# First attention: the bursts between the heads placed anew on three engines

**Profiler page.** One profiled execution on the slowest core, in us unless ns is written; L12 is line 12 of the kernel. 1 busy time (PEld: TensorE's weight loads), 2 busy tenths in 40 slices (PEclk: granted clock), 3 DMA queues, 4 the chain that ended last, 5 costly groups with the idle time before them and its releaser, 6 DMA issues.

```text
span 1298.3 us, 33300 instructions
## 1 busy us (share of the span) xinstructions
PE 1127.0 (87%) x11462; PEld 669.0 (52%) x11462; DVE 989.6 (76%) x2827; ACT 796.9 (61%) x1440; POOL 375.9 (29%) x644
## 2 busy tenths in 40 slices
PE   1498888888888888888769999999999999999998
PEld 0234444444444444443236666666666666666676
DVE  2767887888888888876467888787888887897773
ACT  0046665666666666666647666777667677667744
POOL 5343554444445555540021011111011110011000
PEclk9999997999999999997778999999999999999999
DMA  3000000000000000000010110000000000000000
GB/s 95 5 10 15 15 17 17 17 17 17 13 17 13 17 17 17 17 11 27 5 46 1 26 26 6 20 24 24 24 19 5 24 24 24 24 11 14 18 10 17
DMA packets 50452, 24.90 MB, mean 19 GB/s; under 512 B 5984, under 2 KB 49888, under 8 KB 50400
## 3 DMA queue, kind: packets, MB, share of 16 engines
q1 hardware_dynamic: 50400, 24.21, 6.9%
HBM read 15.28 MB, written 8.39 MB: 18 GB/s over the span
## 4 chain that ended last, share of the span: by engine, by line
PE 43%; POOL 19%; ACT 17%; issue 11%; DVE 8%; ACTq 1%; POOLq 0%; DMA 0%; SPq 0%; DVEq 0%
PE bank L558 39%; ACT Kexp L1383 7%; ACT hmid L1458 4%; POOL xn L431 4%; POOL stack L461 3%; ACT prob L1361 3%; POOL sq L443 2%; DVE smax L1053 2%; PE bank L599 2%; POOL rstd L428 2%; POOL sq L445 2%; POOL stack L456 2%; ACT prob L1394 1%; POOL feat L453 1%; DVE prob L1057 1%
## 5 line engine op out<-in xcount | busy, mean ns | idle before, releaser
L975 DVE TENSOR_REDUCE rowmin<-bank 128x2 f32<-128x512 f32 x512 | 336.9, 687 | 119.0 <-PE bank L558 114.7
L1361 ACT ACTIVATE prob<-bank 128x512 f32<-128x512 f32 x512 | 301.4, 607 | 204.8 <-PE bank L558 203.8
L558 PEld LDWEIGHTS bank<-w_sb,hmid 128*128 128x128 f32 x2048 | 244.0, 192 | 24.1 <-issue 12.3
L558 PE MATMUL bank<-w_sb,hmid 128*128 128x128 f32 x2048 | 248.5, 276 | 0.2 <-issue 0.2
L1458 ACT ACTIVATE hmid<-bank,up_scale 128x512 f32<-128x512 f32 x256 | 175.9, 732 | 111.3 <-PE bank L558 111.1
L558 PE MATMUL bank<-QKT 32*128 32x256 f16 x2048 | 199.4, 285 | 31.9 <-ACT prob L1361 15.4
L1383 ACT ACTIVATE Kexp<-bank,head_bias,head_mask 128x512 f32<-128x512 f32 x256 | 187.8, 846 | 42.5 <-PE bank L558 42.5
L1266 DVE SCALAR_TENSOR_TENSOR acc<-bank,gate,acc 128x128 f32<-128x128 f32 x512 | 143.3, 342 | 72.9 <-PE bank L558 70.8
L487 POOL TENSOR_TENSOR rstd<-mv,epsilon 128x4 f32<-128x4 f32 x16 | 8.9, 553 | 503.9 <-DVE mv L1204 503.9
L558 PEld LDWEIGHTS bank<-QKT 32*128 32x128 f16 x2048 | 68.0, 94 | 155.6 <-issue 68.4
L558 PE MATMUL bank<-prob,V 128*25 128x256 f32 x2048 | 147.3, 408 | 0.0
(11 more groups left out here) (177 smaller groups left out, 1622.4 us busy)
## 6 DMA issues: line engine op xcount, KB each, us to landing
x_in<-in_L_attn_x SPq DMA_DIRECT2D x32, 128.0 KB, 2.1
z_scratch<-z_out SPq DMA_DIRECT2D x32, 128.0 KB, 1.8
xg<-in_L_attn_x SPq DMA_DIRECT2D x64, 64.0 KB, 2.0
zg<-z_scratch SPq DMA_DIRECT2D x64, 64.0 KB, 1.9
out<-acc SPq DMA_DIRECT2D x64, 64.0 KB, 1.6
QKT<-shiftT SPq DMA_DIRECT2D x128, 4.0 KB
w_sb<-in_L_ffn_w SPq DMA_DIRECT2D x1, 1024.0 KB, 6.1
wo<-in_L_attn_Wo SPq DMA_DIRECT2D x16, 4.0 KB
```

What stands on the lines that cost most here:

```text
L558: return pe.matmul(o, l, r, start=start, stop=stop, skip_group_check=True)
L975: dve.tensor_reduce(rowmin[h // 8][:, :, h % TILE_ROWS, h // TILE_ROWS % HALF], row_scores[i % 3][:].rearrange("p (s t) -> p s t", s=ST), ...
L1361: act.activation(prob[:, h % 8].rearrange("p t s -> p (t s)"), col_scores[h % 2][:], ACT.Exp, scale=exp_register).then_inc(s_exp, 1)
```

**Starting point.**

- median of 3 runs: 1299.6 us
- profiled execution: 1300.59 us, span 1298.3 us
- granted TensorE clock, mean: 0.972
- TensorE matmul busy, whole span: 1127.0 us (87%)
- VectorE, ScalarE, GpSimd busy: 989.6 (76%), 796.9 (61%), 375.9 us (29%)
- 350 to 500 us (first attention): TensorE, VectorE, ScalarE, GpSimd: 127.10, 122.80, 98.14, 75.55 us of 150; clock 1.00
- 200 to 350 us: the same: 128.33, 119.39, 94.34, 73.95 us of 150; clock 0.95

**Task.**

```python
# x: (32, 256, 128), H = 16 heads, D = 8
xn = layernorm(x)
q, k, v = split_heads(xn @ Wq), split_heads(xn @ Wk), split_heads(xn @ Wv)
qc, kc = q - q.mean(-1), k - k.mean(-1)
cov = einsum('bhsd,bhtd->bhst', qc, kc) / D
scores = cov + q_var[..., :, None] * k_var[..., None, :] / D
attn = softmax(scores, axis=-1)
first = merge_heads(einsum('bhst,bhtd->bhsd', attn, v)) @ Wo
result = xn + first + ffn(xn)      # ffn: causal attention, top-2 of 8 experts
```

**Modification.** Nothing is computed otherwise. Each table gives new places to the same bursts, and on VectorE the order within a place changes: the statistics and the second shift split now stand ahead of the place's maximum, and half 0 ahead of the first shift split. `PE_PV` moves the value products of groups 0 and 2 one head later.

```diff
--- before.py
+++ after.py
@@ -39,10 +39,10 @@
 
 
 LEAD = 4
-PE_AT = dict(half1=0, out=3, merge=5, half0=8, project=11, v=2, shift0=6, x=9, qk=11, shift1=14)
-DVE_AT = dict(half1=1, statistics=0, out=4, shift0=5, half0=9, shift1=12)
-ACT_AT = dict(copy_out=2, v=3, merged=6, shift0=7, x=10, features=12, output=13, shift1=15)
-PE_PV = (5, 9, 13, 1)
+PE_AT = dict(half1=0, out=4, merge=7, half0=9, project=11, v=2, shift0=8, x=11, qk=13, shift1=15)
+DVE_AT = dict(half1=1, statistics=0, shift1=13, out=4, half0=8, shift0=4)
+ACT_AT = dict(copy_out=2, v=4, merged=7, shift0=8, x=11, output=12, features=13, shift1=15)
+PE_PV = (6, 9, 14, 1)
 
 
 PE_G = dict(hn=0, q=2, k=4, v=12, pv=4, scores0=14, scores1=14, scores2=15, scores3=15, merge=6, out=9,
@@ -1064,19 +1064,19 @@
                 for h in range(H):
                     if h == DVE_AT["half1"] and nxt:
                         half_out(b + 1, 1 - p, 1)
+                    if h == DVE_AT["statistics"] and norm:
+                        x_statistics(b + 3, 1 - p)
+                    if h == DVE_AT["shift1"] and nxt:
+                        split_shift(b + 1, 1)
                     rows, n, q, i = leading(b, p, h)
                     if rows:
                         take_max(n, i)
-                    if h == DVE_AT["statistics"] and norm:
-                        x_statistics(b + 3, 1 - p)
                     if h == DVE_AT["out"] and prev:
                         normalise_out(b - 1)
+                    if h == DVE_AT["half0"] and prep:
+                        half_out(b + 2, p, 0)
                     if h == DVE_AT["shift0"] and nxt:
                         split_shift(b + 1, 0)
-                    if h == DVE_AT["half0"] and prep:
-                        half_out(b + 2, p, 0)
-                    if h == DVE_AT["shift1"] and nxt:
-                        split_shift(b + 1, 1)
                     first_head(b, h)
 
             def first_head(b, h):
```

**After the run.** New time over old: 0.9383, so faster.

The kernel after takes 1218.0 us (median of 4 runs, 1216.8 to 1226.7) against 1300.1 us before (1299.3 to 1301.7): ratio 0.9383, 95% interval 0.9345 to 0.9421. It is 82 us faster; the forecast was 30 us, and its range (1252 to 1296 us) does not hold the time. Executions of one kernel can fall into a slower state with a lower granted clock; where a kernel shows both, its shortest time is the one compared.

A forecast was written before the change was run, and what follows sets the result against it. TensorE and VectorE, coupled by three row-score banks, were taken to bound the first attention's step. Saved 1.3 + 0.3 + 0.2, given back 0.8, net about 1.0 us over some 30 sequences: 1299.6 - 30, say 1270 us, range 1252 to 1296.

The forecast's parts named there:

- The merge transposes' wait for VectorE's normalised output (o_nat), 1.3 us, goes: First attention's steady step: merge transposes at head 7, behind group 0's value burst, no longer wait for o_nat; 1.3 us saved.
- TensorE's wait for ScalarE's copy of the attention output (oT), 0.3 us, goes: Steady step: output transposes stand a head later, so the oT wait goes; 0.3 us saved per sequence.
- The x transposes no longer wait for GpSimd's xn, 0.2 us: Steady step: x transposes, now at head 11, stop waiting for GpSimd's xn; 0.2 us saved per sequence.
- VectorE's idle 1.11 us ahead of one maximum spreads: Maximum at 317.68: splitting the operand projection from the x transposes spreads VectorE's 1.11 us idle ahead of it.
- VectorE idles 0.4 us ahead of the half-0 evacuation, 0.6 us ahead of a later maximum: Half-0 transposes at head 9, read at head 8: some 0.4 us idle; group 2's value burst behind projection: about 0.6.
- 0.8 us of the 1.8 us are given back, where the next maximum sets the pace: Steady step: 0.8 us of the savings given back per sequence where the next maximum sets the pace; net about 1.0.
- the row pass of a head waits for the maximum two heads back: First attention: the three row-score banks couple TensorE and VectorE at two heads' distance, with 16 maxima of 0.69 us.
- The experts' part is untouched: Experts' part of the kernel: no change there; the 30 us come from some 30 steady sequences.
- the forecast's other side: Half-0 evacuation holds back maxima and later row passes; waits change places, 0.3 us worse per sequence, about 1309 us; slower 0.11.

**Why the prediction was right in direction and too small in size.**

The main cause of the 82 us: in the new places the bursts on TensorE stand behind the work of the other engines that they need, so its repeated waits (1.32 us for VectorE's normalised output in each step, and smaller ones) are gone, and the step of one sequence falls from 17.04 to 14.69 us. From 200 to 500 us the named idle time of TensorE is 41.5 us in 17.4 steps before, 2.4 us a step, and 8.0 us in 20.4 steps after, 0.4 us a step. That is 2.0 of the 2.35 us. The rest lies in TensorE's busy time: over ten steps at full clock before (319.76 to 490.11 us) it was busy 14.48 us a step, over twelve after (309.96 to 486.17 us) 14.16 us; what shortened it is not shown. No one place does it: the moves pay only together. With one of three moved groups put back, the kernel took 1284.7 us (the first shift transposes), 1317.2 us (output and merge transposes, one run) and 1299.3 us at best (x transposes and operand projection; the other three runs took 1322 to 1329 us), so each undoes most or all of the gain.

The waits of TensorE for VectorE's maxima (rowmin) and for ScalarE's probabilities, 200 to 500 us (us in total, times, longest us), before:

```profile
PE bank L558 <- ACT prob L1361: 6.0, 16, 0.4
PE bank L558 <- DVE rowmin L975: 5.2, 18, 0.3
```

and after, where none for the probabilities is left:

```profile
PE bank L558 <- DVE rowmin L975: 7.7, 23, 0.4
```

Point by point:

- *The merge transposes' wait for VectorE's normalised output (o_nat), 1.3 us, goes.* Right: it is zero after. But it goes only in company. With the merge transposes alone moved the kernel took 1393.0 us, 7% more than before, because TensorE then ran into the shift transposes and waited 1.88 us there for VectorE's split. The old wait had hidden that one.
- *TensorE's wait for ScalarE's copy of the attention output (oT), 0.3 us, goes.* Right, 7.4 us fell to 1.0 us in total.
- *The x transposes no longer wait for GpSimd's xn, 0.2 us.* Right on the direction; the wait was 1.4 us in 17.4 steps, so 0.1 us a step went. That is not what the new place is worth: with the x transposes and the operand projection put back in the kernel after, the wait for xn is 1.78 us a step.
- *VectorE's idle 1.11 us ahead of one maximum spreads.* Right, and it carried no term of the sum: it is 0.52 us after, and VectorE's idle time ahead of its maxima fell from 52.8 to 22.9 us between 200 and 500 us. What stood in the gap before was TensorE's output projection (0.71 us) and operand projection (1.13 us) in a row, not the value products.
- *VectorE idles 0.4 us ahead of the half-0 evacuation, 0.6 us ahead of a later maximum.* The first is not there: the evacuation starts at 305.82 while the last of four maxima is ending at 305.87. The second is (0.62 us, ending at 311.79), and no wait of TensorE stands with it.
- *0.8 us of the 1.8 us are given back, where the next maximum sets the pace.* This is the step that failed. From 200 to 500 us TensorE's wait for rowmin was 5.2 us in 17.4 steps before and 7.7 us in 20.4 after, 0.30 and 0.38 us a step, so under 0.1 us was given back in place of 0.8. The term rests on the sentence that the row pass of a head waits for the maximum two heads back. With three banks it waits for the one three heads back: `row_ready` for place i, from place 3 on, asks for i - 2 finished maxima, that is up to number i - 3. Maxima in a row also start every 0.60 us (four in 2.47 us), while the forecast laid them at the 0.69 us that one lasts. That these two made the difference is read from the code and the rows; no run varied them. What is left is one wait of 0.34 us a step (once at 308.41 us of the profile), and it stands where the coupling is tightest: at place 0 of a sequence `row_ready` asks for all sixteen maxima of the one before, the last of them taken just before.
- *Left out of the sum.* TensorE's wait for ScalarE's probabilities, 6.0 us in 17.4 steps before (0.34 us a step), is gone as well, and the forecast had put it at nothing; which move took it away is not shown. With the 0.3 us less of busy time the parts come within 0.05 us of the 2.35 us measured, where the forecast had 1.0.
- *The experts' part is untouched.* Right: about 647 us from the last store to the end in both.

Two more things were not in the forecast. The first is what VectorE's own table gains, worth 12.9 us: with it put back alone the kernel took 1230.9 us. By splitting the first shift right behind the normalisation, VectorE comes ahead of most of GpSimd's stack subtraction. Beside it the second operation of the split took up to 0.63 us before, and at most 0.30 us after (median 0.17 and 0.16 us).

The second is TensorE's clock. Before, the wait for o_nat cost its 1.32 us in each step, but only once in the profiled loop did the clock fall to 0.50 at it, 4.7 us in all. So the clock is a small part of the gain itself. It is a large part of what a half-done change costs. With the first shift transposes put back, a wait of 1.23 us is followed in nearly every step by about 3 us at 0.50; the step is 17.07 us, 2.4 us more than after, where the steps without the fall took 15.9 to 16.1 us, and the value products behind the wait go from 1.06 to 1.94 us. So the forecast's other side (waits change places, 1309 us) named a real mechanism, and one that is dearer than its 0.3 us a sequence. The Trainium skill, TensorE: Matmul & The Clock Gate, section "Part 1: The HAM clock gate", says that the throttled state is the default and that activity releases it; by that rule a kernel with fewer idle gaps keeps the full clock. The traces agree for the most part: the clock was 1.00 from 110 to 500 us with 0.4 us of waits a step, and 0.82 to 0.91 in five kernels with a wait of 1.2 to 1.9 us in most steps; but the kernel before, with 1.32 us in each step, had 0.98.

Open: why the same wait of 1.32 us let the clock fall once in the loop before, but at 19 of 22 such waits (110 to 520 us) with the x transposes and the operand projection moved alone; the runs show that it does, not what decides it. Also open is the share of the other moves (half-0 and second shift transposes, ScalarE's copy of v), which no run put back alone, and why the first z store comes 6.7 us earlier.

**What to carry to other kernels.**

A wait that repeats in each step of a software-pipelined loop hides the waits behind it; to size its removal, walk on to the next burst of the same engine and ask when its producer is done, and move the whole row of bursts: with parts of the moves on TensorE the kernel took 1284.7 to 1393.0 us, with all of them 1218.0 and with none 1300.1. Count from the semaphore's own number how many buffers apart two engines are, at the turn of the loop too, and take the pitch of back-to-back instructions (0.60 us here), not the duration of one (0.69 us), for the engine that may set the pace. Where TensorE's remaining wait is over a microsecond in each step, look at the granted clock right behind it before judging the placement: here it nearly doubled the price of a 1.23 us wait, from 1.3 to 2.4 us a step.

**What the runs showed of the hardware.**

The granted clock fell from 1.00 to 0.50 during or shortly behind single waits of TensorE of 1.2 to 1.9 us, in an engine busy 86 to 89% of the span, and came back after 3 to 14 us in which it was busy without such a wait: 16 value products took 1.92 to 1.94 us in place of 1.06 us. Such a wait was not needed each time: with the merge transposes moved alone four of the twenty falls came behind a wait of 0.54 us, and with VectorE's table put back one, of 3 us, came behind 0.69 us.

VectorE's shift split depends on what GpSimd does beside it. Its two second operations took 0.24 us together with GpSimd idle, and 0.69 to 0.79 us beside GpSimd's stack subtraction. The Trainium skill, SBUF — State Buffer, section "SBUF: two separate sides", describes a port pair that the two share as an exclusive lock: a VectorE operation with two SBUF inputs and a GpSimd operation that reads SBUF hold it in turn, each for the whole instruction. The trace fits: in the run with the merge transposes moved alone GpSimd's subtractions end at 301.56; of VectorE's two operations, begun at 300.97, the first ends at 301.58 and the second at 301.66.
